# End of the second attention: the first column half's sum, the waits on the output turns, and the reciprocals in another order

### Which function is being tuned?

```python
x = x + _L0_xattn_ref(_layernorm(x, axis=-1), ...)
x = x + _L0_ffn_ref(_layernorm(x, axis=-1), ...)
x = x + _L1_xattn_ref(_layernorm(x, axis=-1), ctx_2048, L1_xattn_Wq, L1_xattn_Wk, L1_xattn_Wv)
x = x + _L1_ffn_ref(_layernorm(x, axis=-1), ...)
...
def _L1_xattn_ref(x, context, Wq, Wk, Wv):
    ...
    attn = jax.nn.softmax(scores, axis=-1)
    out = jnp.einsum('bhnm,bhmd->bhnd', attn, v)
    return out.transpose(0, 2, 1, 3).reshape(b, n, NHEADS * HEAD_DIM)
def _layernorm(x, axis=-1, eps=1e-05):
    m = jnp.mean(x, axis=axis, keepdims=True)
    v = jnp.var(x, axis=axis, keepdims=True)
    return (x - m) / jnp.sqrt(v + eps)
```

### What does the change do?

Before, the reciprocals of a half wait for both its tiles, the last copies of c = 1 stand between the first half's products and its sum, and the first half's statistics stand ahead of all reciprocals of the second half. After, each reciprocal waits for its own tile; the first half's sum stands ahead of the last copies; the second half's first reciprocal stands ahead of the statistics of the first half, its first product behind them, and its second tile's reciprocal and product behind that.

```diff
@@ -1486,37 +1486,41 @@
                         mixed_copy(0, 1, slice(0, 4))
                 dve.wait_ge(x_added, 2)
 
-                def attended(c):
-
-                    dve.wait_ge(rrt_ps, 2 * c + 2)
-
-                    def heads(r, s):
-
-
-                        parts = ps[:, turned_bank(c, r), s * G4:]
-                        return bass.AP(tensor=parts.tensor, offset=parts.offset,
-                                       ap=[list(parts.ap[0]), [2 * G4, 2], [P + HD1, 4], [1, HD1]])
-
-                    def recips(r):
-                        return r1[:, 16 * c + 8 * r:16 * c + 8 * r + 8].rearrange("p (g h) -> p g h", h=4)
-
+                def heads(c, r, s):
+
+                    parts = ps[:, turned_bank(c, r), s * G4:]
+                    return bass.AP(tensor=parts.tensor, offset=parts.offset,
+                                   ap=[list(parts.ap[0]), [2 * G4, 2], [P + HD1, 4], [1, HD1]])
+
+                def recips(c, r):
+                    dve.wait_ge(rrt_ps, 2 * c + r + 1)
+                    return step(dve.reciprocal(r1[:, 16 * c + 8 * r:16 * c + 8 * r + 8].rearrange("p (g h) -> p g h", h=4),
+                                               heads(c, r, 1)[:, :, :, 0]))
+
+                def divided(c, r, found):
+                    cols = slice(c * P + r * ROWS, c * P + (r + 1) * ROWS)
+                    dve.wait_ge(dve_step, found)
+                    return step(dve.tensor_tensor(y1[:, cols].rearrange("p (g h d) -> p g h d", h=4, d=HD1), heads(c, r, 0),
+                                                  r1[:, 16 * c + 8 * r:16 * c + 8 * r + 8].rearrange("p (g h) -> p g h", h=4)
+                                                  .unsqueeze(3).broadcast_to([P, 2, 4, HD1]), ALU.mult))
+
+                def added(c, found):
                     own_cols = slice(c * P, (c + 1) * P)
-                    for r in range(2):
-                        last = step(dve.reciprocal(recips(r), heads(r, 1)[:, :, :, 0]))
-                    dve.wait_ge(dve_step, last)
-                    for r in range(2):
-                        cols = slice(c * P + r * ROWS, c * P + (r + 1) * ROWS)
-                        last = step(dve.tensor_tensor(y1[:, cols].rearrange("p (g h d) -> p g h d", h=4, d=HD1), heads(r, 0),
-                                                      recips(r).unsqueeze(3).broadcast_to([P, 2, 4, HD1]), ALU.mult))
-                    if c == 0:
-                        for first in (0, 2):
-                            mixed_copy(1, 1, slice(first, first + 2))
-                    dve.wait_ge(dve_step, last)
+                    dve.wait_ge(dve_step, found)
                     return dve.tensor_tensor(x[:, own_cols], x[:, own_cols], y1[:, own_cols], ALU.add)
 
-                after(attended(0))
+                first = [recips(0, r) for r in range(2)]
+                last = [divided(0, r, first[r]) for r in range(2)][-1]
+                half = step(added(0, last))
+                for start in (0, 2):
+                    mixed_copy(1, 1, slice(start, start + 2))
+                first = recips(1, 0)
+                dve.wait_ge(dve_step, half)
                 dve.bn_stats(stat[:, 0:6], x[:, 0:P])
-                attended(1).then_inc(x_added, 1)
+                divided(1, 0, first)
+                first = recips(1, 1)
+                last = divided(1, 1, first)
+                added(1, last).then_inc(x_added, 1)
 
             def attend2():
 
```

### What did one profiled run look like?

One profiled execution on the slowest core, in us unless ns is written; L12 is line 12 of the kernel. 1 busy time (PEld: TensorE's weight loads), 2 busy tenths in 40 slices (PEclk: granted clock), 3 DMA queues, 4 the chain that ended last, 5 costly groups with the idle time before them and its releaser, 6 DMA issues.

```text
span 157.6 us, 2942 instructions; the slowest of 8 cores (155.5 to 157.6 us)
## 1 busy us (share of the span) xinstructions
PE 148.4 (94%) x1065; PEld 119.6 (76%) x1065; DVE 106.8 (68%) x287; ACT 87.3 (55%) x159; POOL 33.4 (21%) x35
## 2 busy tenths in 40 slices
PE   7639999999999999999999999999999999899993
PEld 6524457587887988889957887888889977578992
DVE  0428955885769958729948799799448946655641
ACT  3006344459997976299693393765288422262630
POOL 2510304120139981000010100000000001315910
PEclk9987999999999999999999999999999999999999
DMA  5699999999998700039992039999999753000000
GB/s 100 180 270 325 292 204 313 343 310 338 300 317 292 278 21 4 0 100 324 287 282 111 0 137 279 282 290 313 331 346 342 273 157 123 6 0 0 0 0 33
DMA packets 9715, 31.13 MB, mean 198 GB/s; under 512 B 1499, under 2 KB 3558, under 8 KB 8166
## 3 DMA queue, kind: packets, MB, share of 16 engines
q1 hardware_dynamic: 9558, 30.96, 63.1%
q10 hardware_dynamic: 144, 0.00, 0.0%
HBM read 30.82 MB, written 0.13 MB: 196 GB/s over the span
## 4 chain that ended last, share of the span: by engine, by line
PE 81%; DVE 7%; DMA 5%; issue 2%; ACT 1%; SPq 1%; POOL 0%; DVEq 0%; ACTq 0%
PE ps L705 19%; PE ps L736 16%; PE ps L625 7%; PE ps L576 6%; DMA ct<-ctx_t 5%; PE ps L715 5%; PE ps L588 4%; PE ps L824 3%; PE ps L841 3%; PE ps L730 2%; PE ps L797 2%; PE ps L553 2%; PE ps L560 2%; PE ps L639 1%; DVE low_ring L1360 1%
## 5 line engine op out<-in xcount | busy, mean ns | idle before, releaser
L959 ACT ACTIVATE high_ring<-up_ring 128x1024 fp32r<-128x1024 f32 (+3 forms) x30 | 27.7, 974 | 7.3 <-DMA up_ring<-w_in 7.3
L736 PE MATMUL ps<-down_ring,ht 128*128 128x256 f32 (+2 forms) x116 | 27.8, 381 | 0.0
L1360 DVE TENSOR_TENSOR low_ring<-up_ring,high_ring 128x1024 fp32r<-128x1024 f32 (+2 forms) x24 | 26.2, 1129 | 0.0
L506 POOL TENSOR_TENSOR rstd<-var_eps,mhalf 128x1 f32<-128x1 f32 x8 | 4.7, 590 | 91.0 <-DVE var_eps L1213 80.9
L705 PE MATMUL ps<-high_ring,xt_h 128*128 128x512 f32 (+3 forms) x60 | 23.9, 400 | 0.0
L736 PEld LDWEIGHTS ps<-down_ring,ht 128*128 128x128 f32 (+2 forms) x116 | 20.7, 190 | 2.5 <-issue 0.3
L705 PE MATMUL ps<-low_ring,xt_h 128*128 128x512 f32 (+3 forms) x60 | 22.3, 373 | 0.0
L1057 ACT ACTIVATE s_act<-ps,rstd 128x512 f32<-128x512 f32 (+5 forms) x18 | 10.8, 601 | 13.0 <-PE ps L705 9.9
L705 PE MATMUL ps<-high_ring,xt_l 128*128 128x512 f32 (+3 forms) x60 | 17.4, 372 | 0.0
L524 POOL TENSOR_TENSOR low_ring<-up_ring,high_ring 128x1024 fp32r<-128x1024 f32 (+1 forms) x6 | 12.6, 2146 | 3.7 <-issue 3.7
L705 PEld LDWEIGHTS ps<-high_ring,xt_h 128*128 128x128 f32 x60 | 11.3, 189 | 1.6
(11 more groups left out here) (226 smaller groups left out, 250.6 us busy)
## 6 DMA issues: line engine op xcount, KB each, us to landing
up_ring<-w_in SPq DMA_DIRECT2D x11, 1024.0 KB, 10.5
down_ring<-w_in SPq DMA_DIRECT2D x12, 512.0 KB, 11.9
down_ring<-w_in SPq DMA_DIRECT2D x4, 384.0 KB, 11.4
up_ring<-w_in SPq DMA_DIRECT2D x2, 768.0 KB, 13.4
ct<-ctx_t SPq DMA_DIRECT2D x2, 512.0 KB, 7.4
cn<-ctx_n SPq DMA_DIRECT2D x1, 1024.0 KB, 13.7
up_ring<-w_in SPq DMA_DIRECT2D x2, 512.0 KB, 16.8
rest_w<-rest_in SPq DMA_DIRECT2D x1, 1024.0 KB, 19.5
```

Source lines behind the costliest of these rows:

```text
L736: last = pe.matmul(ps[:, Y_BANK, 0:D], ht[0:size, g % 2, a:a + P], down_ring[0:size, slot, c * D:(c + 1) * D], start=first and c == 0, sto ...
L959: return act.activation(dst, src, ACT.Copy)
L1360: last = dve.tensor_tensor(low_halves(g, a, b), weights(g, a, b), highs(g, a, b).bitcast(F32), ALU.subtract)
```

### How long did it take before?

| what | value |
|---|---|
| time, median of 3 | 159.16 us (159.09 to 159.94) |
| span of the profiled execution (slowest core) | 157.6 us |
| spans of the 8 cores | 155.5 to 157.6 us |
| TensorE matmuls, busy share of the span | 94% |
| VectorE / ScalarE / GpSimd, busy share | 68% / 55% / 21% |
| chain that ended last: TensorE / VectorE / DMA | 81% / 7% / 5% |
| DMA share in 57.6 to 61.0 us, where the change acts | 0.00 |
| granted TensorE clock there | 1.00 |

### What was expected?

VectorE was taken to set the pace where the change acts, with TensorE's weight loads idle 0.38 us. Behind the transposes, 0.18, 0.22 and 0.29 us remained, gaining about 0.25 us: 159.16 less 0.25 is 158.9 us, between 158.4 and 159.5 us.

### Did it help?

New time over old: 1.0053, so slower.

| what | before | after |
|---|---|---|
| time, median | 159.9 us (22 runs) | 160.46 us (22 runs) |
| ratio, with 95% interval | 1 | 1.0053 (1.0029 to 1.0077) |
| span of the profiled execution (slowest core) | 157.6 us | 157.3 us |
| VectorE's busy time in it, on the eight cores | 106.4 to 106.8 us | 107.6 to 107.9 us |

The kernel is slower by about half a per cent: 0.0053 of 159.9 us is 0.85 us, with 0.46 to 1.23 us in the interval. (The runs taken with the result are more than the three shown ahead of the prediction, and their median before is 159.9 us.) Ratios here compare fast runs alone, without those more than 1.5% over their kernel's fastest or slowed on one die, while the medians, which differ by 0.56 us, are of all runs.

What follows compares the result with a forecast made beforehand.

Steps and rivals of the forecast that it cites:

- The step that failed: VectorE, ahead of the last copies: the first half's sum, 0.29 us, fits the 0.42 us wait for TensorE.
- The chain of late copies: Sum running late on the slowest core delays copies, second tile's transposes and everything behind: about 159.4 us; slower by over 0.5%: 0.07.
- The gain of the other parts: Second half's sum on VectorE ends near 59.72 us instead of 59.97 us, about 0.25 us gained, passing on in full.
- The floor: Second half's transposes, 57.65 to 58.94 us, 1.29 us long; one reciprocal, one product and the sum stay behind them.

### Why was the prediction wrong?

I forecast 158.9 us, 0.25 us less, and the kernel became slower by 0.53% (0.29 to 0.77%). Of the distance from 158.9 us to the measured median of 160.46 us, 0.74 us lies in the starting point and not in the change: the time before was 159.16 us in the three runs that I started from, and 159.9 us in all 22.

**The step that failed** was that the first half's sum would be "0.29 us long if it takes as long as the second's" and would fit the 0.42 us in which VectorE waited for TensorE ahead of its last copies of mixed scores. It took 1.51 to 1.56 us on all eight cores. The main cause of the slower time is that GpSimd's last 1024-column subtract was running in that gap: the sum, which reads two SBUF tiles (`x` and `y1`), did not finish until 0.15 us after that subtract. With the copies behind it in VectorE's order, the copies started 0.77 us late, the second tile's transposes waited for them, and the statistics that close the norm and the first FFN matmul came 0.56 and 0.54 us later than before, counted from M, the start of TensorE's last 32 mixing matmuls (slowest cores; 0.54 to 0.62 us over all cores). Nothing behind took it back: from M to the last instruction the cores took 0.52 us longer in the mean. All of these lie within the measured 0.46 to 1.23 us; a further 0.3 us to the middle of that interval is not resolved.

**That this is the cause is shown from both sides.** With the product left in PSUM, so that the sum read one SBUF tile only, the sum in the same place took 0.29 us, the copies started on time and the kernel took 0.9974 of the time before (0.9941 to 1.0008). With GpSimd's last subtract cut into eight pieces the sum took 0.46 us and ended 0.15 us behind the running piece. With the sum alone moved ahead of the copies, and the rest as before, the kernel took 1.0037 of the time before (1.0003 to 1.0071); there, on the one core whose GpSimd was done 0.5 us sooner, the sum was 0.5 us shorter.

The Trainium skill, "SBUF — State Buffer", section "Who interferes with whom", says that a VectorE instruction with two SBUF inputs contends with a GpSimd instruction that reads SBUF, because the second input comes through a read interface that the two engines share, and that an instruction with one SBUF input at most, outside certain modes, does not contend. The traces here agree: 1.52 us with two SBUF inputs and 0.29 us with one, beside the same GpSimd instruction.

**Where the error could have been seen.** The kernel before ran that subtract until 58.40 us, with the sum, there behind the copies, issued at 58.36 us, 0.04 us ahead of that end, so that the sum's 0.28 us there was the length of one that had all but missed the conflict. I read the gap on VectorE's own rows and on TensorE's, and not on GpSimd's.

**The chain of late copies** was in the forecast as the way to a slower time: copies that start late hold up the second tile's transposes and all behind them. That held: the transposes waited 0.57 us for the copies. It was priced at 159.4 us, 0.24 us over the time before, and thought of as a sum that ends late by a little; the measured delay of the copies is 0.77 us.

**The gain of the other parts** was about right. With the sum put back behind the copies and the rest of the change kept, the closing statistics started 0.18 us earlier than before; with the sum early and its product in PSUM, 0.20 us; 0.25 us was forecast. To the last instruction 0.14 and 0.20 us were left of it, in the mean of the cores, so it passed on about in full. The floor, the end of the second half's transposes, which the last reciprocal has to wait for, held: that reciprocal started at M + 2.59 and M + 2.55 us in the two, on the slowest cores, where the reciprocals before started at M + 2.55 us. The step from that reciprocal to the product was 0.23 to 0.24 us and from the product to the sum 0.26 us, so that the second half's sum ended 0.04 to 0.07 us later than I had summed. With the sum put back the kernel took 0.9994 (0.9959 to 1.0028): a gain of this size is seen in the trace but is too small for the times.

### What carries over to other kernels?

Before an instruction is moved into an idle gap of its engine, look at what the other engines run in that gap, and at where both inputs lie: here a sum of two SBUF tiles went from 0.29 to 1.52 us because a GpSimd subtract was running. The delay showed here as a longer instruction and, in the chain of waits, as "issue", and not as a wait, so compare the length of the same instruction in two places and look for the GpSimd instruction that ends just ahead of it. Where the move is wanted, take one input from PSUM (0.29 us here), or shorten the GpSimd instruction (0.46 us here).

### What did the runs show of the hardware?

In the kernel after, with the sum moved alone and with GpSimd's last subtract in pieces, all 24 cores agreed on one distance: the sum ended 0.15 us behind the end of the GpSimd instruction that was running, whether it had been held for 1.2, 1.0, 0.5 or 0.2 us beyond its own 0.29 us. GpSimd paid nothing that I can see: its 1024-column subtract took 2.35 to 2.39 us with a sum held behind it and 2.35 to 2.38 us without. Cutting it has a price on GpSimd's side: a piece of 128 columns took 0.47 us where an eighth of 2.37 us is 0.30 us, and the work ended at M + 3.03 us in place of M + 1.97 us (M as above, slowest cores).
